# A triangular block inverse moved to GpSimd, small join tiles with ACT evictions, and one convolution tap written from PSUM

### What is the reference?

```
q, k, v   = silu(conv4(x Wq)), silu(conv4(x Wk)), silu(conv4(x Wv))     # causal, 4 taps, q and k normalised
decay     = exp(-exp(A_log) * softplus(x Wfa Wfb + dt_bias)); beta = sigmoid(x Wb)
NT        = strictly triangular matrix of decayed, beta-scaled products k_i . k_j   (128 x 128)
X         = inverse(I + N)                # unit triangular, needed as X and as its transpose
delta     = X (v*beta - prediction of the carried state); out = products of q with keys and state
```

### Which lines change?

The block inverse goes to GpSimd, in a transposed form, at the end of GpSimd's step h-1; the blocks leave `k_nt2` after level 4 (block size 16) instead of after level 6, as eight stores of 64-byte rows into a packed scratch. The results of levels 5 and 6 are copied by ACT as 32- and 64-wide tiles instead of by DVE's masked copies. The joins move one slot ahead (slots 1, 2, 3); the first stays on DVE, those to 64 and 128 use 32- and 64-wide matmuls with ACT evictions. ACT writes the last (unshifted) tap of each convolution from PSUM into `k_qkv`, and DVE adds the other three. The hardware loops over the heads are unrolled.

```diff
             def blocks_out(h, slot):
 
-                sp.wait_ge(s["p_ev"], h * 14 + 14)
-                sp.dma_start(square(2), k_nt2[slot][:, :, 0, :]).then_inc(s["nb_out"], 16)
-                sp.wait_ge(s["nb_out"], h * 16 + 16)
-                sp.dma_start(bl_nt[0:NBLK], on_diagonal(2)).then_inc(s["nb_in"], 16)
+                sp.wait_ge(s["p_ev"], h * 10 + 10)
+                for r in range(C // BASE):
+                    at = slice(r * BASE, (r + 1) * BASE)
+                    sp.dma_start(nb_dram.rearrange("(c r) j i -> r j c i", r=C // BASE)[r],
+                                 k_nt2[slot][at, :, 0, at]).then_inc(s["nb_out"], 16)
+                sp.wait_ge(s["nb_out"], h * 128 + 128)
+                sp.dma_start(bl_nt[0:NBLK], nb_dram).then_inc(s["nb_in"], 16)
...
 # TensorE
+            def join32_y(h, slot):
+
+                pe.wait_ge(s["z_ev"], h * 2 + 2)
+                for c in range(NCH):
+                    for a in range(2):
+                        lo, up = slice(64 * a, 64 * a + 32), slice(64 * a + 32, 64 * a + 64)
+                        mm = pe.matmul(ps[up, a, c * 32:(c + 1) * 32], k_nt2[slot][lo, c, 0, up], k_x[lo, c, lo],
+                                       start=True, stop=True)
+                mm.then_inc(s["y_mm"], 1)
+
+            def join32_z(h):
+
+                pe.wait_ge(s["ja_ev"], h * 4 + 1)
+                for c in range(NCH):
+                    for a in range(2):
+                        lo, up = slice(64 * a, 64 * a + 32), slice(64 * a + 32, 64 * a + 64)
+                        pe.matmul(ps[up, 2 + a, c * 32:(c + 1) * 32], k_up[up, c, up], k_y[up, c, lo],
+                                  start=True, stop=True)
+                        mm = pe.matmul(ps[lo, 2 + a, c * 32:(c + 1) * 32], k_y[up, c, lo], k_up[up, c, up],
+                                       start=True, stop=True)
+                mm.then_inc(s["z_mm"], 1)
...
                     if inverse:
-                        if 2 <= n < 2 + len(JOINS):
-                            inverse_y(h, slot, n - 2)
+                        if n == 1:
+                            join16_y(h, slot)
+                        elif n == 2:
+                            join32_y(h, slot)
+                        elif n == 3:
+                            join64_y(h, slot)
+                        elif n == 4:
+                            first_values(h)
...
 # ScalarE
                 for n in range(3):
                     act.wait_ge(s["hp_mm"], h * 4 + (n + 1))
+                    if n == 0:
+                        wait(act, "b_kq", h)
+                    if n == 2:
+                        wait(act, "vb_done", h)
+                    act.activation(k_qkv[:, n, :], pb(bank[n], 2), ACT.Copy,
+                                   scale=col("kconv", h * (3 * DC) + n * DC + DC - 1))
...
+            def pairs_copied(h, slot, n, g):
+
+                act.wait_ge(s["p_mm"], h * 14 + (2 * n + g + 1))
+                bs = LEVELS[n]
+                for a in range(C // 2 // bs):
+                    lo = slice(2 * a * bs, (2 * a + 1) * bs)
+                    i = act.activation(k_nt2[slot][lo, 4 * g:4 * g + 4, :, (2 * a + 1) * bs:(2 * a + 2) * bs],
+                                       pb(4 + g)[lo, :].rearrange("p (c q n s) -> p c q n s", c=4, q=2, s=bs)
+                                       [:, :, :, a, :], ACT.Copy)
+                i.then_inc(s["pa_ev"], 1)
...
                 if front:
                     front_copies(h + 2, (6, 6, 6))
+                    front_silu(h + 2, 0)
                     front_abs(h + 2, 6)
-                    for n in range(2):
-                        front_silu(h + 2, n)
+                if inverse:
+                    join32_rows(h)
+                    join32_joined(h)
+                if front:
+                    front_silu(h + 2, 1)
                 if post:
                     post_rms(h - 1, 6)
                 rest = front_rest(h + 2, (6, 6))
-                if front:
-                    next(rest)
+                if inverse:
+                    join64_rows(h)
+                    join64_joined(h)
...
 # GpSimd
+            def base_inverse(h):
+
+                bl_chain.base, bl_chain.n = h * BL_OPS, 0
+                xt, nt, tmp = bl_xt[0:NBLK], bl_nt[0:NBLK], bl_t[0:NBLK]
+                pool.wait_ge(s["nb_in"], h * 16 + 16)
+                wait(pool, "xb_out", h * 32)
+                bl_chain(pool.tensor_tensor(xt, bl_eye[0:NBLK], nt, ALU.subtract))
+                for j in range(1, BASE - 1):
+                    cols = BASE - 1 - j
+                    bl_chain(pool.tensor_tensor(tmp[:, 0:j, 0:cols], xt[:, 0:j, j:j + 1].to_broadcast([NBLK, j, cols]),
+                                                nt[:, j:j + 1, j + 1:].to_broadcast([NBLK, j, cols]), ALU.mult))
+                    bl_chain(pool.tensor_tensor(xt[:, 0:j, j + 1:], xt[:, 0:j, j + 1:], tmp[:, 0:j, 0:cols],
+                                                ALU.subtract))
+                pool.tensor_copy(bl_x[0:NBLK], xt.rearrange("p j i -> p i j")).then_inc(s["bl_done"], 1)
...
                 if front:
                     softplus(h + 2)
+                base_inverse(h + 1)
...
-            with pool.Fori(1, H - 2) as h:
+            for h in range(1, H - 2):
                 step(h)
```

More of the change, by code:

```diff
@@ L34 @@
 BASE = 16
-JOINS = [bs for bs in LEVELS if bs >= BASE]
 NBLK = N // BASE
 DIAG = BASE * (C + 1)
+BL_OPS = 2 + 2 * (BASE - 2)
 HF = 4 * D
@@ L384, in _ @@
             tail(1)
[L385 to L393, removed]
+            for h in range(2, H):
                 if h + 2 < H:
@@ L725, in self_products @@
                     wait(pe, "kt_sb", h)
+                else:
+                    wait(pe, "pa_ev", h * 4)
                 for c in range(4 * g, 4 * g + 4):
@@ L738, in pair_products @@
                     pe.wait_ge(s["fk_ev"], h * 14 + (2 * (n - 1) + g + 1))
-                    pe.wait_ge(s["p_ev"], h * 14 + (2 * (n - 1) + g + 1))
+                    if n < 6:
+                        pe.wait_ge(s["p_ev"], h * 10 + (2 * (n - 1) + g + 1))
+                    else:
+                        pe.wait_ge(s["pa_ev"], h * 4 + (g + 1))
                 for c in range(4 * g, 4 * g + 4):
@@ L767, in inverse_y, with join16_z @@
                     mm.then_inc(s["y_mm"], 1)
-            def inverse_z(h, n):
-                bs = JOINS[n]
+            def join16_z(h):
                 for g in range(2):
-                    pe.wait_ge(s["y_ev"], h * (2 * len(JOINS)) + (2 * n + g + 1))
+                    pe.wait_ge(s["y_ev"], h * 2 + (g + 1))
                     for c in range(4 * g, 4 * g + 4):
                         at = (c % 4) * C // 2
[L775 to L778, removed]
+                        low = k_y[:, c, :].rearrange("p (n two s) -> p n two s", two=2, s=16)[:, :, 0, :]
+                        upp = k_up[:, c, :].rearrange("p (n two s) -> p n two s", two=2, s=16)[:, :, 1, :]
+                        pe.matmul(ps[:, 2 + g, at:at + C // 2], k_up[:, c, :], low, start=True, stop=True)
                         mm = pe.matmul(ps[:, 2 + g, 256 + at:256 + at + C // 2], k_y[:, c, :], upp,
@@ L781, in inverse_z, with join64_y, join64_z @@
                     mm.then_inc(s["z_mm"], 1)
+            def join32_y(h, slot):
[16 more added lines that the diff above has]
+                mm.then_inc(s["z_mm"], 1)
+            def join64_y(h, slot):
+                pe.wait_ge(s["ja_ev"], h * 4 + 2)
+                for c in range(NCH):
+                    mm = pe.matmul(ps[64:P, 0, c * 64:(c + 1) * 64], k_nt2[slot][0:64, c, 0, 64:C],
+                                   k_x[0:64, c, 0:64], start=True, stop=True)
+                mm.then_inc(s["y_mm"], 1)
+            def join64_z(h):
+                pe.wait_ge(s["ja_ev"], h * 4 + 3)
+                for c in range(NCH):
+                    mm = pe.matmul(ps[0:64, 2, c * 64:(c + 1) * 64], k_y[64:P, c, 0:64], k_up[64:P, c, 64:C],
+                                   start=True, stop=True)
+                mm.then_inc(s["z_mm"], 1)
             def first_values(h):
-                pe.wait_ge(s["z_ev"], (h + 1) * (2 * len(JOINS)))
+                pe.wait_ge(s["ja_ev"], h * 4 + 4)
                 pe.wait_ge(s["vt_sb"], h + 1)
@@ L846, in step @@
                     if inverse:
-                        if 2 <= n < 2 + len(JOINS):
-                            inverse_z(h, n - 2)
+                        if n == 1:
+                            join16_z(h)
+                        elif n == 2:
+                            join32_z(h)
+                        elif n == 3:
+                            join64_z(h)
+                        elif n == 4:
+                            states(h, slot)
                         elif n == 5:
-                            states(h, slot)
-                        elif n == 6:
                             second_values(h)
@@ L888, in _ @@
             step(1, 1)
-            with pe.Fori(0, (H - 4) // 2) as i:
```

(116 more changed lines are left out.)

55 lines of the change are left out of this document (27 added, 28 removed).

### What did one profiled run look like?

The page is one execution under the profiler, slowest core; times in us unless marked ns, Lnnn a source line. Parts: engine busy times, 40 slices in busy tenths (PEclk is TensorE's granted clock), DMA queues, the critical chain, the costliest instruction groups (busy, mean ns, idle before and its releaser), DMA issues.

```text
span 2554.9 us, 24004 instructions
## 1 busy us (share of the span) xinstructions
PE 1785.7 (70%) x8160; PEld 1190.3 (47%) x8160; DVE 1691.5 (66%) x2410; ACT 846.9 (33%) x941; POOL 415.6 (16%) x363
## 2 busy tenths in 40 slices
PE   3515656613399994467788887888877878767498
PEld 0101111213155552245666666666655766657347
DVE  6589999485111112368798888988888888874511
ACT  2322222112033330143454433444334544332330
POOL 0000000001600006222222222222222212221000
PEclk9858777856699997678899998999999999988797
DMA  6403333001255552101101111111111011111000
GB/s 228 134 17 115 115 114 115 35 0 57 103 158 174 178 156 87 49 23 44 37 28 39 43 39 46 24 43 38 34 46 40 28 38 34 39 31 32 3 0 17
DMA packets 167244, 164.91 MB, mean 65 GB/s; under 512 B 57560, under 2 KB 139032, under 8 KB 165616
## 3 DMA queue, kind: packets, MB, share of 16 engines
q1 hardware_dynamic: 162544, 151.28, 19.6%
q0 software_dynamic: 4608, 12.59, 1.5%
HBM read 119.47 MB, written 44.37 MB: 64 GB/s over the span
## 4 chain that ended last, share of the span: by engine, by line
PE 39%; DVE 23%; issue 7%; DMA 6%; POOL 4%; ACT 2%; SPq 0%; DVEq 0%; POOLq 0%; ACTq 0%
PE ps L524 5%; PE ps L743 5%; PE ps L765 5%; PE ps L611 4%; DVE arena L1587 4%; DMA arena<-diag_scratch 3%; DVE arena L1582 3%; PE ps L779 3%; PE ps L574 2%; DVE y_acc L1623 2%; PE ps L918 2%; PE ps L778 2%; PE ps L573 2%; DVE y_acc L1619 2%; POOL arena L1721 2%
## 5 line engine op out<-in xcount | busy, mean ns | idle before, releaser
L1747 POOL TENSOR_TENSOR arena<-arena 128x256 f32<-128x256 f32 x224 | 220.3, 987 | 908.0 <-PE ps L743 907.7
L743 PE MATMUL ps<-arena 128*128 128x128 f32 x1792 | 258.0, 291 | 54.8 <-DVE arena L1587 37.5
L471 PE MATMUL ps<-arena,ident 128*128 128x512 f32 x256 | 176.4, 827 | 170.5 <-DVE arena L1327 170.5
L743 PEld LDWEIGHTS ps<-arena 128*128 128x128 f32 x1792 | 237.5, 204 | 90.2 <-issue 65.2
L1582 DVE TENSOR_TENSOR arena<-arena 128x512 f32<-128x512 f32 x224 | 199.9, 892 | 48.0 <-PE ps L743 32.8
L1587 DVE COPY_PREDICATED arena<-pmask,ps 128x512 f32<-128x512 int32 x224 | 196.5, 877 | 0.0
L765 PE MATMUL ps<-arena 128*128 128x128 f32 x768 | 122.0, 325 | 104.1 <-DMA arena<-diag_scratch 103.9
L1452 DVE TENSOR_TENSOR arena<-arena,ps 48x384 f32<-48x384 f32 x32 | 17.8, 556 | 265.1 <-PE ps L524 265.1
L471 PEld LDWEIGHTS ps<-arena,ident 128*128 128x128 f32 x256 | 54.9, 237 | 292.7 <-DVE arena L1327 186.6
L611 PE MATMUL ps<-x_T,arena 128*128 128x512 f32 x384 | 176.9, 604 | 15.9 <-ACT arena L1133 11.6
L765 PEld LDWEIGHTS ps<-arena 128*128 128x128 f32 x768 | 114.6, 236 | 117.0 <-DMA arena<-diag_scratch 85.8
(11 more groups left out here) (263 smaller groups left out, 3471.6 us busy)
## 6 DMA issues: line engine op xcount, KB each, us to landing
arena<-bc_scratch SPq DMA_DIRECT2D x64, 512.0 KB, 4.5
arena<-diag_scratch SPq DMA_DIRECT2D x32, 512.0 KB, 4.9
arena<-in_w_gu SPq DMA_DIRECT2D x34, 368.0 KB, 3.2
xe_scratch<-arena SPq DMA_DIRECT2D x12, 1024.0 KB, 5.3
arena<-xe_scratch SPq DMA_DIRECT2D x32, 384.0 KB, 4.0
ye_scratch<-arena SPq DMA_DIRECT2D x32, 384.0 KB, 2.9
diag_scratch<-arena SPq DMA_DIRECT2D x18, 512.0 KB, 3.2
arena<-in_w_d SPq DMA_DIRECT2D x34, 256.0 KB, 3.3
```

Of the source, the lines that this page charges most:

```text
L471: mm = pe.matmul(ps[:, 4 * (1 - l) + 2 * e + hf, :], ident[:], mb_yc[:, e, hf * HALF:(hf + 1) * HALF], start=(n == 0), stop=(n == DS - 1))
L743: mm = pe.matmul(ps[:, 4 + g, (c % 4) * C:(c % 4 + 1) * C], k_khat[:, c * C:(c + 1) * C], up, start=True, stop=True)
L1747: pool.tensor_tensor(v, v, hi, ALU.mult).then_inc(s["fk_ev"], 1)
```

### What were the times without the change?

| what | value |
|---|---|
| median of 3 timed runs | 2552.54 us (2550.68 to 2556.6) |
| the profiled execution | 2556.73 us, span 2554.9 us |
| PE busy | 1785.7 us, 70% of the span |
| DVE busy | 1691.5 us, 66% |
| ACT busy | 846.9 us, 33% |
| GpSimd busy | 415.6 us, 16% |
| chain that ended last | PE 39%, DVE 23%, issue 7%, DMA 6%, GpSimd 4%, ACT 2% of the span |

### What was expected?

A loop through several engines, not one engine, was taken to bound the 16-head stage: about 61 us plus 5 us, rounded to 68, is 11 us less for 15 heads, about 165 us off 2552.5: 2388 us, range 2300 to 2490.

### What happened to the run time?

Change in run time: +10.1%.

The changed kernel took 2810.89 us in the median of 4 runs, the kernel before 2551.61 us beside it: a ratio of 1.1015, 95% interval 1.0993 to 1.1036. It is 259 us slower.

A forecast was written before the change was run, and what follows sets the result against it.

The forecast's parts named there:

- a loop of 68 us per head: Loop through several engines once per head, with the change: about 61 us plus 5 us for waits, rounded up.
- VectorE is relieved: Per head, inverse, copies, subtractions and three taps leave VectorE: some 20 us off, from 66.7 to about 47 us.
- the 9 us that were counted: ScalarE's busy time per head was to gain some 9 us from 34.6 us and stay under 45 us.
- The 28 chained operations on GpSimd: Block inverse on GpSimd: about 0.5 us an operation, wait included, 14 us in all, ending at 1950.5.
- The stretch from the last key decay to the finished inverse: On GpSimd: last decay ends about 1933.0, softplus takes until 1936.4, then 14 us of inverse, to 1950.5.
- the premise that the levels behind the join would take as long as before: Part of the loop behind the join: unchanged in length, with one more pair level but less VectorE work.
- 5 us for waits: Added per loop for ScalarE's join evictions behind the front copies and TensorE waiting on GpSimd's first decays.
- The transfers: Two transfers after the inverse: to stay at 2.55 and 5.52 us, 9 us with their issues, to about 1960.
- about 58 us a head: TensorE's busy time: to lose about 5 us of joins from 62.9 us and become the busiest engine.
- The rival in the prediction: GpSimd over 1 us per chained operation, next decays late: loop 15 us over forecast, near 2590 us; slower 0.10.
- The tap: Convolution: three taps taken off VectorE, counted within its relief of some 20 us per head.

### Why was the prediction wrong?

The forecast was 2388 us, 165 us faster; the kernel took 2810.9 us, 259 us slower. It added up a loop of 68 us per head, from 79.3 us before; the loop became 95.6 us. These steps held: VectorE is relieved, by 16.6 us per head (66.7 to 50.1) where about 20 were counted. ScalarE gained the 9 us that were counted (34.6 to 43.8). The 28 chained operations on GpSimd were counted at 14 us and took 14.5, and 16.9 us with the first subtraction and the last copy. The stretch from the last key decay to the finished inverse fell from 36.5 to 19.2 us, where 17.5 were counted.

**The main cause.** The step that failed was the premise that the levels behind the join would take as long as before. The stretch from the first join to the last decay grew from 33.9 to 61.1 us per head, and that growth of 27.2 us is more than the whole loss of 16.3 us per head (79.3 to 95.6). The prediction had seen one more pair level there and had added 5 us for waits. The change moved the joins one slot ahead in TensorE's fixed order. What stood ahead of the join and ran in the inverse's shadow, two projections of 3.6 us and one pair level, now stood behind it, on the loop; and the joins' evictions came to stand behind silus, a norm and their table loads on ScalarE, in front of which TensorE waited 4.3 and 8.0 us a head. With the joins put back one slot later and the second eviction ahead of the norm, and the block inverse, tiles, tap and unrolled loops all left as changed, the kernel took 2502.7 us: 308 us less, and 2.0% faster than the kernel before (interval 1.8 to 2.3%). The stretch was 34.5 us there. So what was moved was a gain, and where it was put in the queues cost more than that gain. Even so the loop was 75.2 us and not 68. From the inverse to the first join it took 21.5 us where the forecast had 9 for the transfers, and TensorE was busy 17.9 of them with what stood ahead of the join.

**ScalarE's order** alone, with the evictions taken to the front of it and the joins left in their early slots, was worth 114 us (2697.0 us). The prediction had 5 us a head for this and for waits on GpSimd together; the trace had 12.3 us for the two evictions and up to 5.2 us for GpSimd's first decays. By the trace the first of the two waits feeds the second: behind it the pair products come late, with them VectorE's convolution, and with that the silu ahead of the second eviction. The Trainium skill, "PSUM — Partial Sum Buffer", section "Engine vs sequencer instructions", says that the queues of ScalarE, VectorE and GpSimd are strictly first in, first out; the trace agrees: the 0.59 us eviction ran only when the silu ahead of it had sat idle 6.95 us.

**The transfers** were taken to stay at 9 us. From the end of the inverse to the join it took 15.3 us. In SyncE's program the load of a beta row, which waits for GpSimd's product of the values, stands ahead of the inverse's stores. In the kernel before, that product was done at 1956.4 and the inverse at 1969.5, so the load (the first line) was out long before the stores (the second):

```profile
1956.61 0.36 SPq L354 DMA_DIRECT2D arena<-beta_scratch  x1
...
1969.11 1.30 SPq L367 DMA_DIRECT2D diag_scratch<-y_acc  x2
```

On GpSimd the product comes behind the inverse, and the stores were issued 4.4 us after the inverse was ready. With the beta row's load behind the inverse's transfers, and nothing else changed, the kernel took 2708.1 us, 103 us less. When the 28 small operations were left out altogether the kernel gained only 56 us, and TensorE's wait for the transfer stayed at up to 5.2 us. With the evictions early as well, the blocks lay ready for 16 us before their store was issued. The operations left out and the load moved were not run together. With the joins one slot later the hold of 4.4 us was still there, and TensorE's projections filled it; so the gains of the single edits are not to be added up.

**TensorE's clock** was not in the forecast as a cost. TensorE's busy time was to fall from 62.9 to about 58 us a head and rose to 66.7. In the changed kernel the granted clock was 0.84 over a loop and 0.70 in the 21 us with the two waits for ScalarE, against 0.96 over a loop before. The long waits slowed the work behind them as well: a group of eight pair instructions took 2.07 us after the 8 us wait and 1.06 us at the upper level. The same 432 instructions took TensorE 66.7 us a head in the changed kernel and 59.5 us with the joins later, near the 58 that were forecast.

**The rival in the prediction** had the right sign by the wrong mechanism: over 1 us for each chained operation on GpSimd. Their median was 0.28 us, and with the gaps between them they took 0.52 us each. Its sum was also too low: 15 us on top of a loop of 68 us is 83 us, which gives about 2610 us and not 2590. The Trainium skill, "GPSIMD Engine Reference", section "Elementwise — side-by-side cycle accounting", has an addition of 2048 elements at 4497 ns on GpSimd and 2293 ns on VectorE. Here the factor was smaller. The chained operations, 14 to 56 elements long, took 0.28 us in the median on GpSimd and 0.20 us on VectorE before, a factor of 1.4; single ones of 56 elements took 0.29 us after 0.21 us. The mean of 0.298 us for 56 elements on VectorE, from which the prediction started, contains a few longer ones of 0.57 us.

**The tap** was booked as relief for VectorE and was: with the tap alone given back to VectorE, the kernel took 2845.8 us, 35 us more.

What stays open is how the 308 us divide exactly between the slots and ScalarE's order, which depend on each other.

### What carries over to other kernels?

When a change shortens one leg of a loop through several engines, list what every fixed-order queue does in its shadow, and ask for each operation moved to a queue what stands ahead of it there and what that waits for. A slot is not a detail of a change: the same operations cost 10% in one slot, and gained 2% one slot later with ScalarE's order adapted. On TensorE, count besides a new wait the slower work behind it, where the trace shows it at the lower clock: here 13 us less idle time a head came with 7 us less for the same work.

### What did the runs show of the hardware?

In the changed kernel the 64 matmul instructions of the second product, on tiles of 32 x 32 at different partitions, started at 1986.88 and were done at 1987.65, each modelled at 0.19 to 0.21 us: 0.77 us for all, so they overlap in the profile; the first product's 32 took 0.69 us. The 32 full-height instructions of 64 columns that the first join needs took 3.7 us (1970.44 to 1974.12). The Trainium skill, "TensorEngine Tiling (Array Packing)", section "Tiling Modes", says that different tiles can load weights and multiply in parallel; the trace agrees.

On GpSimd most of the chained operations took 0.2 to 0.3 us, but a few in each inverse took 1.1 to 1.4 us at the same sizes (1.33 and 1.20 us for 64 x 44 elements at 2030.1 and 2031.5). No run here shows what they met.
